# State-space weights split into f16 halves during the attention, and loaded by transposing DMAs

## The edit

In each of the 64 attention steps GpSimd now issues loads of one hs and one gate tile and of one 128 x 512 piece of the output weights (and every fourth step a B or C piece and a broadcast row of the norm weight), and multiplies the output piece by the norm weight. ScalarE and VectorE make the f16 halves, and GpSimd's transfers store them in DRAM (`pair_cut`, `bc_cut`, `out_cut`). The state-space stage loads those halves by DMAs with `transpose=True`; its TensorE transposes of weights and its halving are gone, and `b_hs` uses the bank that they had. Scores for the maximum are taken four in one step and four in the next, with the other work on VectorE and ScalarE moved accordingly; the maximum's row moves in one DMA in place of two, and the attention's output is stored as the whole 128 x 512 tile in one DMA in place of four of 5 rows each, then read back in 512 B pieces.

```diff
+        m.pair_cut = nc.dram_tensor("pair_cut", [PAIRS, 2, 2, P, D], F16, kind="Internal").ap()
+        m.bc_cut = nc.dram_tensor("bc_cut", [4 * 2 * GROUPS, 2 * P // 4, D], F16, kind="Internal").ap()
+        m.out_cut = nc.dram_tensor("out_cut", [2, D, INTER], F16, kind="Internal").ap()
...
# attention, SyncE
-                    for e in range(2):
-                        sp.dma_start(q_b[k % 4][MAX_ROW:MAX_ROW + 1, e, :],
-                                     neg_row[k % 2][8 * e:8 * e + 8, :]
-                                     ).then_inc(row_landed[k % 2], 16)
+                    sp.dma_start(q_b[k % 4][MAX_ROW:MAX_ROW + 1, :, :], neg_row[k % 2][:, :]
+                                 ).then_inc(row_landed[k % 2], 16)
...
-                    for j in range(4):
...
+                    sp.dma_start(out_rows[ds(pr, 1)].rearrange("a p q -> (a p) q"), ot[k % 2][:, :]
+                                 ).then_inc(out_landed[k % 2], 16)
...
# attention, GpSimd
+                def load_weights(pr, k):
+                    alone(pool, m.held)
+                    pool.dma_start(pair_raw[k % 2][:, :, :], w_pairs[ds(pr, 1)].rearrange("t p z n -> (t p) z n")
+                                   ).then_inc(w_landed[k % 2], 16)
+                    pool.dma_start(out_raw[k % 2][:, :], w_out[k % 4][:, ds((pr - k % 4) * P, D)]
+                                   ).then_inc(w_landed[k % 2], 16)
+                    if k % 4 == 0:
+                        pool.dma_start(norm_raw[:, :], norm_w[ds(pr * P, D)].partition_broadcast(P)
+                                       ).then_inc(norm_landed, 16)
...
+                def store_weights(pr, k):
+                    alone(pool, m.held)
+                    pool.dma_start(m.pair_cut[ds(pr, 1)].rearrange("t a s p n -> (t p) (a s) n"),
+                                   pair_p[k % 2][:, :, :, :].rearrange("p a s n -> p (a s) n")
+                                   ).then_inc(cut_stored[k % 2], 16)
+                    pool.dma_start(out_to[k % 4][:, :, ds((pr - k % 4) * P, D)], out_p[k % 2][:, :, :]
+                                   ).then_inc(cut_stored[k % 2], 16)
...
+                def weigh_out(pr, k):
...
+                    nc.gpsimd.tensor_tensor(out_raw[k % 2][:, :], out_raw[k % 2][:, :], norm_raw[:, :], ALU.mult
+                                            ).then_inc(out_weighted, 1)
+
                 def step(pr, k):
+                    weigh_out(pr, k)
+                    if has(pr - 1):
+                        pool.wait_ge(cut_lo, pr * 2)
+                        store_weights(pr - 1, k + 3)
...
                     if has(pr + 1):
+                        pool.wait_ge(out_weighted, pr + 1)
+                        load_weights(pr + 1, k + 1)
                         value_slot(pr + 1, k + 1)
...
# attention, TensorE
+                        if u < 3 and has(pr + 1):
+                            for n in range(4 + u, 5 + u + u // 2):
+                                scores_for_max(pr + 1, k + 1, n)
+                        if u == 3 and has(pr + 1):
+                            turn_max(pr + 1, k + 1)
                         if u >= 4 and has(pr + 2):
-                            scores_for_max(pr + 2, k + 2, 2 * u - 8)
-                            scores_for_max(pr + 2, k + 2, 2 * u - 7)
-                        if u == 1 and has(pr + 1):
-                            turn_max(pr + 1, k + 1)
+                            scores_for_max(pr + 2, k + 2, u - 4)
...
# attention, ScalarE (VectorE makes the low halves in low_pair and low_out)
+                def high_pair(pr, k):
+                    act.wait_ge(w_landed[k % 2], (pr - k % 2) * 16 + 32)
+                    after(act, cut_stored[k % 2], (pr - k % 2) * 16)
+                    nc.scalar.activation(pair_p[k % 2][:, :, 0, :], pair_raw[k % 2][:, :, :], ACT.Copy, scale=WS
+                                         ).then_inc(cut_hi, 1)
...
# reading the attention's output back
-                    sp.dma_start(mixed[:, g, :], out_rows[32 * g:32 * g + 32, 0:4, :]).then_inc(mix_landed, 16)
+                    for b in range(2):
+                        sp.dma_start(mixed[:, g, :].rearrange("p (h b q) -> p h b q", h=2, b=2)[:, :, b, :],
+                                     rows[32 * g:32 * g + 32, b, 0:4]).then_inc(mix_landed, 16)
...
# state space, SyncE
+    def turned_pair(sp, n, k):
+        src = m.pair_cut[ds(n, 1)].rearrange("t a s p n -> (t a s p) n")
+        sp.dma_start(w_pair[k][:, :, :], src, transpose=True).then_inc(in_landed[k], 16)
...
             def load_pair(g, j, k):
-                n = g * GP + j
-                sp.wait_ge(w_lo, g * 18 + j * 2 + CREDIT)
-                load(sp, raw[k], in_landed[k], n + HS_T, n + GATE_T)
+                sp.wait_ge(half_ready, g * 36 + j * 4 + CREDIT)
+                alone(sp, m.held)
+                turned_pair(sp, g * GP + j, k)
 
             def load_out(g, j, k):
                 n = g * GP + j
-                sp.wait_ge(wo_turned, n - 1 + CREDIT)
-                sp.dma_start(raw_out[k][:, :, :], w_out[:, :, ds(n * P, P)]).then_inc(out_landed[k], 16)
+                sp.wait_ge(out_ready, g * TT + CREDIT)
+                alone(sp, m.held)
+                sp.dma_start(wout_p[:, j, :, :].rearrange("p s n -> p (s n)").unsqueeze(1) if isinstance(j, int) else
+                             wout_p[:, ds(j, 1), :, :].rearrange("p j s n -> p j (s n)"),
+                             m.out_cut.rearrange("s n i -> (s n) i")[:, ds(n * P, P)], transpose=True
+                             ).then_inc(wout_landed[k], 16)
...
# state space, TensorE, ScalarE, VectorE
-            def turn(src, a, tile):
...
-            def turn_out(g, j, k):
...
-            def cut(a, tile):
...
-            def cut_out(g, j):
...
```

More of the change, by code:

```diff
@@ L556, in attention @@
         ot = [sb2(f"out_t{k}", [P, 512]) for k in range(2)]
+        pair_raw = [sb2(f"pair_raw{k}", [P, 2, D]) for k in range(2)]
+        out_raw = [sb2(f"out_raw{k}", [P, D]) for k in range(2)]
+        norm_raw = sb2("norm_raw", [P, D])
+        bc_raw = sb2("bc_raw", [P, D])
+        pair_p = [sb2(f"pair_parts{k}", [P, 2, 2, D], F16) for k in range(2)]
+        out_p = [sb2(f"out_parts{k}", [P, 2, D], F16) for k in range(2)]
+        bc_p = sb2("bc_parts", [P, 2, D], F16)
+        w_in = d["L0_attn_b_in_proj_w"]
+        w_pairs = w_in[0:2 * PAIRS * P, :].rearrange("(z t p) n -> t p z n", z=2, p=P)
+        w_bc = w_in[B_TILE * P:(B_TILE + 2 * GROUPS) * P, :].rearrange("(q r) n -> q r n", r=P // 4)
+        w_out = d["L0_attn_b_out_proj_w"].rearrange("(t p) i -> t p i", p=P)
+        out_to = m.out_cut.rearrange("s (t p) i -> t p s i", p=P)
+        norm_w = d["L0_attn_b_norm_w"]
+        out_weighted, cut_hi, cut_lo, bc_hi, bc_lo = (
+            sem("cut_" + n) for n in ("out_weighted", "hi", "lo", "bc_hi", "bc_lo"))
+        w_landed = [sem(f"cut_w_landed{k}") for k in range(2)]
+        cut_stored = [sem(f"cut_stored{k}") for k in range(2)]
+        bc_landed, bc_stored, norm_landed = sem("cut_bc_landed"), sem("cut_bc_stored"), sem("cut_norm_landed")
         (rope_hi, rope_split, proj_done, q_hi, q_lo, s_ready, max_done, neg_turned, neg_out, st_ready, exp_done,
@@ L573, in walk @@
         def walk(eng, step):
-            step(0, 0)
-            with eng.Fori(0, 14) as i:
+            for pr in range(5):
+                step(pr, pr % 4)
+            with eng.Fori(0, 13) as i:
                 for k in range(1, 5):
-                    step(i * 4 + k, k % 4)
+                    step(i * 4 + 4 + k, k % 4)
             for pr in range(57, PAIRS):
@@ new lines, in store_bc @@
+                def store_bc(pr):
+                    pool.wait_ge(bc_lo, pr + 4)
+                    alone(pool, m.held)
+                    pool.dma_start(m.bc_cut[ds(pr, 4)].rearrange("q r n -> (q r) n").rearrange("(s p) n -> p s n", p=P),
+                                   bc_p[:, :, :]).then_inc(bc_stored, 16)
+                def weigh_out(pr, k):
+                    if k % 4 == 0:
+                        pool.wait_ge(norm_landed, pr * 4 + 16)
+                    pool.wait_ge(w_landed[k % 2], (pr - k % 2) * 16 + 32)
+                    nc.gpsimd.tensor_tensor(out_raw[k % 2][:, :], out_raw[k % 2][:, :], norm_raw[:, :], ALU.mult
+                                            ).then_inc(out_weighted, 1)
@@ L683, in step @@
                         value_slot(pr + 1, k + 1)
+                load_weights(0, 0)
+                load_bc(0)
                 value_slot(0, 0)
                 walk(pool, step)
+                pool.wait_ge(cut_lo, 2 * PAIRS)
+                store_weights(PAIRS - 1, PAIRS - 1)
+                for k in range(2):
+                    pool.wait_ge(cut_stored[k], 16 * PAIRS)
+                pool.wait_ge(bc_stored, 16 * 2 * GROUPS)
             @block.tensor
@@ L766, in _ @@
                 for n in range(2):
-                    for u in range(8):
+                    for u in range(8 - 4 * n):
```

(109 more changed lines are left out.)

168 lines of the change are left out of this document (76 added, 92 removed).

## What the kernel has to compute

```python
x = x + attn_a(layernorm(x))      # 4 x 256 tokens, 512 wide; 128 heads, latent 64, rope 64
x = x + ffn(layernorm(x))         # x @ W.T + bias + sum of 8 LoRA terms
x = x + attn_b(layernorm(x))      # state space: 128 heads of 64 channels, 8 groups
x = x + ffn(layernorm(x))

# attn_b
proj = einsum('bsd,ed->bse', x, in_proj_w)          # gate 8192, hs 8192, B 1024, C 1024, dt 128
hBC = silu(causal_conv4(proj[hs, B, C]) + conv_b)
Y = Y_diag + Y_off + hs * D                         # chunks of 128 tokens
g = Y * silu(gate)
g = g * rsqrt(mean(g * g, per group of 1024 channels) + eps) * norm_w
out = einsum('bsi,oi->bso', g, out_proj_w)
```

## The kernel as it stood

| | before |
|---|---|
| device time, median of 3 (us) | 2810.81 (2808.83 to 2813.72) |
| profiled execution, its own time / span (us) | 2809.74 / 2808.0 |
| TensorE busy / weight loads | 2508.4 us (89%) / 1321.9 us (47%) |
| VectorE busy | 1759.2 us (63%) |
| ScalarE busy | 1416.4 us (50%) |
| GpSimd busy | 988.3 us (35%) |
| granted TensorE clock, mean | 0.963 |
| DMA | 239.63 MB, 205,071 packets, 85 GB/s |

### Its profile

One profiled execution on the slowest core, in us unless ns is written; L12 is line 12 of the kernel. 1 busy time (PEld: TensorE's weight loads), 2 busy tenths in 40 slices (PEclk: granted clock), 3 DMA queues, 4 the chain that ended last, 5 costly groups with the idle time before them and its releaser, 6 DMA issues. The chain is left out here.

```text
span 2808.0 us, 51611 instructions
## 1 busy us (share of the span) xinstructions
PE 2508.4 (89%) x15612; PEld 1321.9 (47%) x15612; DVE 1759.2 (63%) x2401; ACT 1416.4 (50%) x2068; POOL 988.3 (35%) x888
## 2 busy tenths in 40 slices
PE   6799999999999682799998999999999999999967
PEld 3344444444444231455555555554554555554543
DVE  4355555555555343687687686786785885876854
ACT  3355555555555302575465464574573763764631
POOL 1000000000000010186384483582781871862851
PEclk8899999999999895899999999999999999999988
DMA  3433433343334203233132132131231330331301
GB/s 107 141 90 90 98 94 90 89 98 93 91 89 98 87 15 23 88 130 109 34 120 93 62 118 67 64 126 57 94 116 38 115 123 13 120 123 34 113 19 45
DMA packets 205071, 239.63 MB, mean 85 GB/s; under 512 B 64512, under 2 KB 132608, under 8 KB 196800
## 3 DMA queue, kind: packets, MB, share of 16 engines
q1 hardware_dynamic: 204992, 238.77, 29.6%
HBM read 174.73 MB, written 12.85 MB: 67 GB/s over the span
## 5 line engine op out<-in xcount | busy, mean ns | idle before, releaser
L806 ACT ACTIVATE probs<-bank 128x512 f32<-128x512 f32 x512 | 304.8, 597 | 410.7 <-PE bank L731 406.0
L1143 PE MATMUL bank<-xT_hi,w_in_h 128*128 128x512 f16 x1152 | 437.7, 380 | 47.5 <-DVE conv L1447 47.5
L1447 DVE SCALAR_TENSOR_TENSOR conv<-bank,chan,conv 128x510 f32<-128x510 f32 (+2 forms) x480 | 351.9, 745 | 169.3 <-ACT conv L1309 140.7
L1143 PE MATMUL bank<-xT_lo,w_in_h 128*128 128x512 f16 x1152 | 437.1, 379 | 0.0
L1143 PE MATMUL bank<-xT_hi,w_in_l 128*128 128x512 f16 x1152 | 437.0, 379 | 0.0
L850 DVE TENSOR_REDUCE neg_max<-bank 128x2 f32<-128x512 f32 x512 | 324.2, 685 | 94.7 <-PE bank L712 94.3
L1619 POOL TENSOR_TENSOR g_t<-acum_slot,cb_diag 128x512 f32<-128x512 f32 x256 | 320.7, 1274 | 73.6 <-ACT acum_slot L1335 70.1
L677 POOL COPY vals_slot<-vals 128x80 f32 (+1 forms) x64 | 16.3, 256 | 848.8 <-PE bank L742 848.8
L1630 POOL TENSOR_TENSOR gated<-y,gate 128x512 f32 (+1 forms) x128 | 198.0, 1547 | 71.6 <-DVE y L1492 71.6
L842 DVE SCALAR_TENSOR_TENSOR q_l<-bank,q_h 128x512 f16<-128x512 f32 x128 | 87.9, 687 | 200.7 <-ACT q_h L785 200.7
L1290 PE MATMUL bank<-wout_h,gated_h 128*128 128x512 f16 x512 | 194.7, 380 | 21.2 <-DVE gated_l L1592 21.2
(11 more groups left out here) (213 smaller groups left out, 4432.6 us busy)
## 6 DMA issues: line engine op xcount, KB each, us to landing
acum_slot<-acum_rows SPq DMA_DIRECT2D x64, 1024.0 KB, 4.8
in_raw<-_L_attn_b_in_proj_w_dram SPq DMA_DIRECT2D x128, 256.0 KB, 4.5
rope_raw<-in_L_attn_a_Wq_rope_dram SPq DMA_DIRECT2D x64, 256.0 KB, 2.8
q_b<-q_h SPq DMA_DIRECT2D x128, 128.0 KB, 2.3
q_a<-q_h SPq DMA_DIRECT2D x128, 128.0 KB, 2.3
q_a<-q_l SPq DMA_DIRECT2D x128, 128.0 KB, 2.4
out_raw<-L_attn_b_out_proj_w_dram SPq DMA_DIRECT2D x64, 256.0 KB, 4.8
grow_slot<-grow_rows SPq DMA_DIRECT2D x128, 128.0 KB, 5.0
```

The costliest lines, as they stand in the source:

```text
L806: nc.scalar.activation(probs[u][:, :, :].rearrange("p e q -> p (e q)"), st_bank[u % 2][:, :], ACT.Exp, scale=EXP_SCALE).then_inc(exp_done, 1)
L1143: last = nc.tensor.matmul(b_proj[h][:, :], x, w, start=i == 0, stop=i == len(passes) - 1)
L1447: nc.vector.scalar_tensor_tensor(acc[:, :, back:], src[:, :, 0:256 - back], chan[:, ds(t0, 1), 3 - back], acc[:, :, back:], ALU.mult, ALU. ...
```

## Measured

Change in run time: +1.7%.

The changed kernel took 2857.82 us, median of 4 (2852.49 to 2863.29), against 2810.3 us before (2808.83 to 2813.72): a ratio of 1.0167, 95% interval 1.0146 to 1.0189. It is slower by about 47 us where 2709 us was forecast.

A forecast was written before the change was run, and what follows sets the result against it. TensorE was taken to bound both large stages. From 2810.8 us, minus 100 for transposes, minus 10 for the spread maximum, plus 8 at the attention's end, gave about 2709 us, between 2655 and 2790.

The forecast's parts named there:

- later landings, no wall: Attention: about 1,280 more pieces per pair raise the DMA share from 0.38 to about 0.73, delaying landings without bounding the step.
- The spread: Attention: spreading the maximum recovers part of TensorE's 24.7 us of idle before the scores, say 10 us.
- The largest term: State-space stage: weight transposes leave TensorE, 77.8 us for input and 38.4 us for output tiles; about 100 us counted.
- The room on VectorE and ScalarE: Attention: halving lifts VectorE to about 607 and ScalarE to about 571 of 945 us, so room remains.
- The 8 us at the attention's end: End of attention: waiting for the last cut stores and reading output back in 512 B pieces costs 8 us more.
- The strongest way to the other side: Attention: GpSimd's issuing and draining takes 17 us a pair, stretching the 14.8 us step; about 2850 us; slower 0.14.

## Afterwards

### Why the prediction was wrong

The forecast was 2709 us, and 2857.8 us were measured. The runs account for the difference in three steps. The kernel before took 2810.5 us; with the rescheduled attention alone it took 2763.1 us; with the new state-space stage and all of the halving, but an eighth of the bytes of its transfers, 2752.4 us; with the full transfers, which is the changed kernel, 2857.8 us. So the attention's new order gave 47 us where 10 were forecast. The second step gave 11 us net, where the state-space stage alone was to give 100: behind the attention's last maximum's row 18 us were gained, and ahead of the first one 7 were lost. The full transfers cost 105 us, where the sum had only 8, for the attention's end.

**The main cause of the slowdown is DMA traffic in the attention.** The prediction raised the DMA share from 0.38 to 0.73 and called that "later landings, no wall". The share came out at 0.79, near that, but partly by luck: it counted 1,280 pieces a pair at 0.065 us where the trace has some 508 packets a pair at 0.17 us on GpSimd's queue, and it divided by a step of 14.8 us where a pair took 13.26. The step that failed is "no wall": a later landing is a wall where the order has no slack. The spread moves the turning of the maximum from the second to the fourth of a step's eight units, so its row has to land in what is left of the step. Without the halving it lands in 1.7 us; with GpSimd's transfers beside it, in 5.1 us (medians). TensorE waited for it in 34 of 64 pairs, 66.4 us in all, and 12.0 us more for moved queries. With the transfers cut to an eighth, and all the halving kept, the row landed in 1.7 us again, a pair took 12.70 us in place of 14.27, and the kernel 2752.43 us in place of 2857.82. About 105 us is thus the price of this traffic, 99 of them in these 63 pairs. TensorE's idle time there grew from 4.3 to 76.8 us; the other 27 us are its own work, the same 5,515 matmuls in 822.1 in place of 795.5 us, at a granted clock of 0.97 in place of 1.00; the clock fell eleven times between 130 and 1016 us, each time just after such a stop. Issuing the row ahead of the 256 KB store gave 33 us back (2824.9 us): with this traffic a place in SyncE's own queue is a part, and GpSimd's transfers beside it are the rest. Where the row meets them, in the DMA engines or at the memory, was not taken apart. By the Trainium skill, "DMA: Bandwidth & Descriptors", section "SWDGE vs HWDGE vs iDMA", GpSimd's and SyncE's transfers use different queues of the same engines, which take turns between them; the trace agrees, with a row that is late though no GpSimd transfer is in SyncE's queue.

**The largest term failed as well: TensorE's work was counted as time.** The prediction read TensorE's 92% busy time in the state-space stage as a bound and took 100 of 116 us for the transposes. They left TensorE, and the walk over seven groups shrank by 10.5 us, since the steady step of a pair stayed at 17.06 us. What they were worth differs within a group. Between the last pair of a group and the first of the next TensorE is busy nearly all the time, before and then after the change (stretch, its length, then busy us of TensorE, its weight loads, VectorE, ScalarE and GpSimd; granted clock, DMA share and GB/s last):

```profile
1692.70:1774.90 82.20, 76.28 (x418) 40.63 (x417) 48.77 (x60) 33.08 (x41) 16.86 (x17) 1.00 0.17 57
```

```profile
1742.80:1822.40 79.60, 73.04 (x384) 37.24 (x383) 46.63 (x55) 29.79 (x35) 17.11 (x17) 0.98 0.08 24
```

There 3.0 us of transposes left and 2.6 us were gained. In the six steady steps of a group 10.8 us of transposes left and nothing was gained; the first step even grew, from 14.8 to 16.2 us. Two timelines show why the steady step did not shrink. These lines are one step after the change (start, us, engine, operation; lines between them are left out):

```profile
1494.94 2.49 POOL L1659 TENSOR_TENSOR g_t<-acum_slot,cb_diag 128x512 f32<-128x512 f32 x2 [1.01 <-ACT acum_slot L1421]
1497.39 1.04 POOL L1648 TENSOR_TENSOR xdec<-xdt,steps_slot 128x512 f32<-128x512 f32 x1
1497.48 1.09 PE L1286 MATMUL bank<-g_t,xdt 128*64 128x128 f32 x16 [1.99 <-POOL g_t L1659]
1498.39 1.26 POOL L1670 TENSOR_TENSOR gated<-y,gate 128x512 f32 x1
1499.87 1.04 POOL L1674 TENSOR_TENSOR sq<-gated 128x512 f32 x1 [0.21 <-POOL gated L1670]
1500.98 1.27 POOL L1676 TENSOR_TENSOR sq_sum<-sq_sum,sq 128x512 f32<-128x512 f32 x1
1502.21 2.50 POOL L1659 TENSOR_TENSOR g_t<-acum_slot,cb_diag 128x512 f32<-128x512 f32 x2
1503.84 1.15 DVE L1552 TENSOR_TENSOR y<-y,off_scaled 128x256 f32<-128x256 f32 x1
1504.91 3.43 DVE L1531 TENSOR_TENSOR acum_slot<-acum_slot,steps_slot 128x1024 f32<-128x1024 f32 x2
1508.38 1.06 ACT L1418 ACTIVATE acum_slot<-acum_slot 128x1024 f32<-128x1024 f32 x1 [1.16 <-DVE acum_slot L1531]
1510.75 2.00 ACT L1421 ACTIVATE acum_slot<-acum_slot 128x1024 f32<-128x1024 f32 x2
1511.96 2.50 POOL L1659 TENSOR_TENSOR g_t<-acum_slot,cb_diag 128x512 f32<-128x512 f32 x2 [1.02 <-ACT acum_slot L1421]
```

From one pair's `g_t` to the next there is a ring: GpSimd works without a gap worth the name until its second `g_t` ends (1494.94 to 1504.71, 9.8 us); VectorE's add to `y` ends only after that (1504.99); then come VectorE's differences (to 1508.34) and ScalarE's clip and exponential, and GpSimd starts again at 1511.96, 17.02 us after. TensorE stands beside the ring and waits for it. The same ring before the change, from one `g_t` to its next turn:

```profile
1443.23 2.50 POOL L1619 TENSOR_TENSOR g_t<-acum_slot,cb_diag 128x512 f32<-128x512 f32 x2 [1.22 <-ACT acum_slot L1335]
...
1460.27 2.50 POOL L1619 TENSOR_TENSOR g_t<-acum_slot,cb_diag 128x512 f32<-128x512 f32 x2 [1.21 <-ACT acum_slot L1335]
```

17.04 us: the transposes filled time in which TensorE would have waited. Shortening one operation of the ring on GpSimd (the sum of squares, 64 of 512 columns) took 27.7 us off the walk before the change and 26.5 us after it, about the same with and without transposes. Moving TensorE's product from the state some 3 us earlier in the step left the steady step at 16.9 us: VectorE's add came earlier, but its differences, now beside GpSimd's `g_t`, took 2089 ns in the mean in place of 1698. That GpSimd's chain takes part in the bound of both kernels is shown by these runs; that a VectorE operation is held by the GpSimd operation that runs beside it is read from the traces (the add's mean is 873 ns, 433 with the shorter sum) and was not tried by itself. The Trainium skill, "SBUF — State Buffer", section "Who interferes with whom", says that a VectorE operation with two SBUF inputs contends with a GpSimd operation that reads SBUF; the trace agrees, with an add that took 1.15 us and ended 0.28 us after GpSimd's operation.

**The spread was right in sign and mis-sized.** It was put at 10 us, a part of the idle time of the maximum's scores. The rescheduled attention without the halving gave 47 us (2763.06 against 2810.48 us): 13.26 to 12.67 us a pair. That run also has the single row move and the store in one piece, so the spread's own share of the 47 us is not known. The idle column of the matmuls did not hold it all; between 300 and 700 us their weight loads had waited 33.3 us for `neg_max` before, and not at all with the spread:

```profile
L712 PEld LDWEIGHTS bank<-key_m,q_b 89*128 89x128 f16 x480 | 41.8, 97 | 57.0 <-DVE neg_max L850 33.3
```

```profile
L708 PEld LDWEIGHTS bank<-key_m,q_b 89*128 89x128 f16 x498 | 48.6, 98 | 52.7
```

**The room on VectorE and ScalarE was judged rightly**: with the halving's work and little of its traffic a pair takes 12.70 us, without any of it 12.67. **The 8 us at the attention's end** did not appear as a loss: from the last row to the first `cb_off` the time fell from 220.0 to 208.6 us. That stretch also lost the first transposes, so what the wait for the last stores and the reading back cost by themselves is not known.

**The strongest way to the other side** was named with 2850 us, close to the 2857.82 measured, but by another mechanism: GpSimd's issuing and draining was to take 17 us a pair and stretch the step. A pair took 14.27 us. GpSimd's own issuing took 0.55 to 0.80 us for one transfer, and between 200 and 1000 us no other engine waited for GpSimd; what held up TensorE was a 4 KB row on another queue. That the number came close is luck.

### What to carry to other kernels

An engine that is 92% busy is not yet the bound: measure the step's period, follow one step from an instruction to its next turn, and see whether the work to be removed lies on that ring. Moving work to an idle stretch costs the landing times of every small transfer there: look for one with little slack between its issue and its use, and keep its issue early when bulk traffic is added. The same removed work can be worth nearly its whole time in one part of a loop and nothing in another. Two changes made together are best priced apart; here one was worth 47 us and the other took more than that back.

### What the runs showed of the hardware that was not expected

A 4 KB move that landed in a median of 1.7 us without GpSimd's transfers took a median of 5.1 us, up to 7.0, with them, at a mean DMA share of 0.79. That mean hides nearly full stretches; these four are of the changed kernel, with stretch, length and TensorE's busy time first, and granted clock, DMA share and GB/s last (in a short stretch the recorded times of packets can add up to a share over 1):

```profile
507.00:511.00 4.00, 4.00 (x34) 1.84 (x33) 3.30 (x5) 2.85 (x6) 1.26 (x1) 1.00 0.21 70
...
540.00:552.00 12.00, 11.94 (x86) 5.43 (x83) 8.65 (x14) 7.77 (x15) 4.32 (x7) 1.00 0.98 277
552.00:556.00 4.00, 1.16 (x4) 0.49 (x5) 1.26 (x2) 0.58 (x2) 2.89 (x4) 0.89 0.87 222
556.00:560.00 4.00, 4.00 (x22) 1.70 (x24) 0.92 (x2) 1.48 (x3) 1.13 (x2) 0.68 1.02 300
```

A row issued at 507.57 us, at a share of 0.21, made TensorE wait for nothing. One issued at 548.22 us, at a share of 0.98, made it wait 2.91 us, and the granted clock then fell for a short while. The transposing loads were no bottleneck: in the state-space walk TensorE waited for no DMA. Those of a pair landed in a median of 4.3 us and those of the output weights in 4.8 us, though they are made of small packets (under 512 B: 275,264 in the run, 64,512 before). The granted TensorE clock was 0.98 (nearly always the level of 2.4 GHz, for short stretches that of 1.2 GHz) between 200 and 1000 us of the changed kernel, where TensorE kept stopping for the row, and 1.00 where it did not stop, with the transfers cut.
